# Four heads of scores side by side in the second cross-attention, and a few steps of the first one moved

### Which function is being tuned?

```python
# layer 0
q = einsum('bfd,dnh->bfnh', layernorm(x), wq) * 32 ** -0.5
k = einsum('btd,dnh->btnh', ctx, wk); v = einsum('btd,dnh->btnh', ctx, wv)
w = softmax(einsum('btnh,bfnh->bnft', k, q) + mask, axis=-1)
x = x + einsum('bfnh,nhd->bfd', einsum('bnft,btnh->bfnh', w, v), wo)
...
# layer 1: the same with biases b_Q, b_K, b_V, b_O, and no mask
scores = einsum('bhqd,bhkd->bhqk', Q, K) / sqrt(32)
attn = einsum('bhqk,bhkd->bhqd', softmax(scores), V)
x = x + attn @ W_O.T + b_O
```

### What was edited?

In layer 1 (`body_quads`) the four heads of a quad are issued pass by pass into banks 2, 3, 4, 5, and the remainder into bank 1 or 4; quad 0 of the next group is issued already at the end of the present one, and its exponentials follow there on ScalarE. Since these banks are shared with queries and shifts, `drained` waits go into `turn`, `queries` and `shifts`. In layer 0 the pairs stay; `turn_max` goes behind the projection of tile 2, and ScalarE's `high_queries(n, 3)` goes ahead of both copies of the reciprocal.

```diff
+        def quad_bank(q, j, last):
+            return bank[(2, 3, 4, 5, 1 if q == 0 or last else 4)[j]]
...
+            def quad(g, b, q, n=None, last=False):
+                G = layer * GROUPS + g
+                if q == 0:
+                    pe.wait_ge(sem("a_mh"), at(ATT, "a_mh", G, 1))
+                    pe.wait_ge(sem("o_free"), at(ATT, "o_free", G, 3))
+                    drained(G, 0)
+                else:
+                    drained(G, 5 * q - 1 if q == 1 or last else 5 * q)
+                if n is not None and q >= 2:
+                    pe.wait_ge(sem("qm_free"), at(ATT, "qm_free", layer * GROUPS + n, 10 if q == 2 else 14))
+                heads = [(j, slice(DH * j, DH * j + DH), slice(KA * j, KA * j + KA)) for j in range(4)]
+                for j, rows, cols in heads:
+                    pe.matmul(quad_bank(q, j, last)[:], kh[rows, b, q, cols], qh[rows, q, :], start=True, stop=False)
+                for j, rows, cols in heads:
+                    pe.matmul(quad_bank(q, j, last)[:], kh[rows, b, q, cols], ql[rows, q, :], start=False, stop=False)
+                for j, rows, cols in heads:
+                    pe.matmul(quad_bank(q, j, last)[:], kl[rows, b, q, 0:KA], qh[rows, q, :], start=False, stop=False)
+                for j, rows, cols in heads:
+                    pe.matmul(quad_bank(q, j, last)[:], sel[rows, j, q:q + 1].broadcast_to([DH, KA]), neg_max[rows, :],
+                              start=False, stop=True).then_inc(sem("sc_done"), 1)
...
+            def body_quads(g, b, n, bn_, nn):           # TensorE, layer 1
+                G = layer * GROUPS + g
+                if n is None:
+                    for q in range(1, QUADS):
+                        quad(g, b, q, last=True)
+                        rest(g, b, q, last=True)
+                        values(g, b, q - 1)
+                    values(g, b, QUADS - 1)
+                else:
+                    turn(n, (0, 1), G)
+                    quad(g, b, 1)
+                    turn(n, (2, 3))
+                    values(g, b, 0)
+                    queries(n, 0, before=G)
+                    rest(g, b, 1)
+                    shifts(n, bn_, 0, G)
+                    queries(n, 1)
+                    quad(g, b, 2, n)
+                    values(g, b, 1)
+                    rest(g, b, 2)
+                    shifts(n, bn_, 1, G)
+                    quad(g, b, 3, n)
+                    values(g, b, 2)
+                    queries(n, 2, before=G)
+                    rest(g, b, 3)
+                    shifts(n, bn_, 2, G)
+                    values(g, b, 3)
+                    queries(n, 3)
+                    shifts(n, bn_, 3)
+                spread_sums(g)
...
+                if n is not None:
+                    turn_max(n)
+                project_high(g, 2)
+                project_low(g, 2)
+                if n is not None:
+                    quad(n, bn_, 0)
+                    rest(n, bn_, 0)
+                project_high(g, 3)
+                project_low(g, 3)
...
             def body(g, b, n, bn_, nn):                 # TensorE, layer 0
...
                 project_low(g, 1)
+                project_high(g, 2)
+                project_low(g, 2)
                 if more:
                     turn_max(n)
-                for t in (2, 3):
-                    project_high(g, t)
-                    project_low(g, t)
+                project_high(g, 3)
+                project_low(g, 3)
...
+            def scale_values(g, n):                     # ScalarE
+                G = layer * GROUPS + g
+                if layer == 0 and n is not None:
+                    high_queries(n, 3)
+                for half in range(2):
+                    cols = slice(GW // 2 * half, GW // 2 * half + GW // 2)
+                    act.wait_ge(sem("a_rc"), at(ATT, "a_rc", G, half + 1))
+                    act.activation(rch[:, cols], rc[:, cols], ACT.Copy).then_inc(sem("a_rh"), 1)
+                    if layer == 1 and half == 0 and n is not None:
+                        high_queries(n, 3)
...
+            def body_quads(g, b, n, bn_, nn):           # ScalarE, layer 1
+                more = n is not None
+                last = not more
+                if more:
+                    feature_major(n, (0, 1))
+                exps(g, 1, (0, 1), last)
+                if more:
+                    feature_major(n, (2, 3))
+                exps(g, 1, (2, 3), last)
+                if last:
+                    exps(g, 1, (4,), last)
+                take_values(g, 0)
+                if more:
+                    high_queries(n, 0)
+                    exps(g, 1, (4,))
+                    high_queries(n, 1)
+                exps(g, 2, (0, 1, 2, 3), last)
...
+                take_values(g, 1)
+                if more:
+                    exps(g, 2, (4,))
+                exps(g, 3, (0, 1, 2, 3), last)
...
+                take_values(g, 2)
+                if more:
+                    high_queries(n, 2)
+                    exps(g, 3, (4,))
+                take_values(g, 3)
+                scale_values(g, n)
+                if more:
+                    exps(n, 0, range(5))
```

More of the change, by code:

```diff
@@ L556, in pe_att, with drained, turn @@
         def pe_att(pe, layer):
-            def turn(g, tiles):
+            def drained(G, units):
+                if layer == 0:
+                    pe.wait_ge(sem("a_ev"), at(ATT, "a_ev", G, units + 2))
+                else:
+                    pe.wait_ge(sem("p_done"), at(ATT, "p_done", G, units))
+            def turn(g, tiles, before=None):
                 G = layer * GROUPS + g
@@ L564, in turn @@
                         pe.wait_ge(sem("o_free"), at(ATT, "o_free", G, 2))
+                    if t == 0 and before is not None:
+                        drained(before, 5)
                     for c in range(C):
@@ L567, in turn, with queries @@
                     mm.then_inc(sem("a_tp"), 1)
-            def queries(g, q, chunks=range(C)):
+            def queries(g, q, chunks=range(C), before=None):
                 G = layer * GROUPS + g
@@ L575, in queries @@
                     pe.wait_ge(sem("qm_free"), at(ATT, "qm_free", G, u + 1))
+                    if before is not None and q in (0, 2):
+                        drained(before, (6, None, 16)[q])
                 for c in chunks:
@@ L580, in queries, with shifts @@
                     mm.then_inc(sem("qm_done"), 1)
-            def shifts(g, b, q):
+            def shifts(g, b, q, before=None):
                 G = layer * GROUPS + g
@@ L588, in shifts @@
                     pe.wait_ge(sem("qm_free"), at(ATT, "qm_free", G, u + 1))
+                    if before is not None and (q, t) in ((0, 0), (1, 1), (1, 2), (2, 0)):
+                        drained(before, {(0, 0): 7, (1, 1): 11, (1, 2): 12, (2, 0): 17}[q, t])
                     o = qm(u)
@@ L604, in turn_max @@
                 mm.then_inc(sem("a_mt"), 1)
[L606 to L610, removed]
             def pair(g, b, q, i, last=False):
@@ L631, in pair @@
                               start=False, stop=True).then_inc(sem("sc_done"), 1)
+            def quad(g, b, q, n=None, last=False):
[18 more added lines that the diff above has]
+                              start=False, stop=True).then_inc(sem("sc_done"), 1)
             def rest(g, b, q, last=False):
                 G = layer * GROUPS + g
-                drained(G, 5 * q + 1 if last else 5 * q + 3)
+                if layer == 0:
+                    drained(G, 5 * q + 1 if last else 5 * q + 3)
+                elif last:
+                    drained(G, 5 * q)
+                elif q > 0:
+                    drained(G, 5 * q + 3)
                 cols = slice(4 * KA, QK)
-                o = score_bank(q, 4, last)
+                o = score_bank(q, 4, last) if layer == 0 else quad_bank(q, 4, last)
                 pe.matmul(o[:], kh[:, b, q, cols], qh[:, q, :], start=True, stop=False)
@@ L710, in ahead @@
                 turn_max(g)
+                if layer == 1:
+                    quad(g, b, 0)
+                    rest(g, b, 0)
+            def body_quads(g, b, n, bn_, nn):
[6 more added lines that the diff above has]
+                    values(g, b, QUADS - 1)
+                else:
+                    turn(n, (0, 1), G)
[19 more added lines that the diff above has]
+                spread_sums(g)
+                project_high(g, 0)
+                project_high(g, 1)
+                project_low(g, 0)
+                project_low(g, 1)
+                if n is not None:
[7 more added lines that the diff above has]
+                project_low(g, 3)
             def body(g, b, n, bn_, nn):
+                if layer == 1:
+                    body_quads(g, b, n, bn_, nn)
+                    return
                 more = n is not None
@@ L793, in exps @@
                     else:
-                        act.activation(pr[:, slot, :], score_bank(q, j, last)[:], ACT.Exp).then_inc(sem("p_done"), 1)
```

(26 more changed lines are left out.)

### What does the profiler show before the change?

One profiled execution on the slowest core, in us unless ns is written; L12 is line 12 of the kernel. 1 busy time (PEld: TensorE's weight loads), 2 busy tenths in 40 slices (PEclk: granted clock), 3 DMA queues, 4 the chain that ended last, 5 costly groups with the idle time before them and its releaser, 6 DMA issues.

```text
span 2057.4 us, 25965 instructions
## 1 busy us (share of the span) xinstructions
PE 1799.0 (87%) x7070; PEld 941.5 (46%) x7071; DVE 1261.8 (61%) x2693; ACT 826.4 (40%) x1550; POOL 721.6 (35%) x656
## 2 busy tenths in 40 slices
PE   6599999999976589999998689999999987599997
PEld 4245544554443334444444345545555445444443
DVE  5867676767542979999987535544655334633343
ACT  3155445445543854454553233343333442211110
POOL 2155445544443036666667121211212023411111
PEclk9799999999987579999999889999999997599999
DMA  5100110000002199000001000000000007422220
GB/s 173 37 31 7 37 37 32 7 17 10 17 1 84 31 346 339 0 0 0 0 0 41 6 1 1 1 0 1 1 0 0 1 1 287 148 72 77 83 80 28
DMA packets 57215, 104.56 MB, mean 51 GB/s; under 512 B 14382, under 2 KB 18478, under 8 KB 55216
## 3 DMA queue, kind: packets, MB, share of 16 engines
q1 hardware_dynamic: 51456, 86.75, 12.5%
q0 software_dynamic: 5680, 16.85, 2.1%
HBM read 51.60 MB, written 53.82 MB: 51 GB/s over the span
## 4 chain that ended last, share of the span: by engine, by line
PE 64%; DVE 12%; issue 11%; POOL 6%; ACT 4%; DMA 1%; DVEq 0%; ACTq 0%; POOLq 0%; SPq 0%
PE bank L577 10%; PE bank L1590 7%; PE bank L1606 4%; DVE mtmp L903 3%; PE bank L1165 3%; PE bank L665 3%; PE bank L657 3%; PE bank L624 3%; PE bank L661 2%; PE bank L691 2%; PE bank L692 2%; PE bank L701 2%; PE bank L1149 2%; PE bank L1183 2%; PE bank L594 2%
## 5 line engine op out<-in xcount | busy, mean ns | idle before, releaser
L577 PE MATMUL bank<-xnT,wq 128*128 128x512 f32 x512 | 251.1, 625 | 4.2 <-DVE mtmp L903 1.5
L363 POOL TENSOR_TENSOR probs<-probs,mk_a 128x512 f32<-128x512 f32 x128 | 163.1, 1303 | 178.6 <-ACT probs L792 178.5
L577 PEld LDWEIGHTS bank<-xnT,wq 128*128 128x128 f32 x512 | 92.9, 195 | 124.7 <-issue 113.0
L1590 PE MATMUL bank<-w_in,mxT 128*128 x312 | 143.5, 603 | 2.1 <-DVE mxT L1656 2.1
L388 POOL TENSOR_TENSOR rcl<-rc,rch 128x256 fp32r<-128x256 f32 x32 | 23.3, 730 | 343.6 <-ACT rch L858 343.6
L657 PE MATMUL bank<-probs,va 128*32 128x512 f32 x512 | 126.9, 614 | 11.5 <-ACT probs L801 9.8
L879 DVE SCALAR_TENSOR_TENSOR ql<-bank,bq,qh 128x512 fp32r<-128x512 f32 x32 | 24.0, 751 | 180.3 <-ACT qh L777 179.3
L794 ACT ACTIVATE probs<-bank 128x512 f32<-128x512 f32 x160 | 87.8, 597 | 115.2 <-PE bank L630 87.0
L1323 DVE MATCH_REPLACE8 Wk<-m,Wk 128x512 f32<-128x512 f32 x192 | 128.3, 676 | 0.0
L792 ACT ACTIVATE probs<-bank 128x512 f32<-128x512 f32 x160 | 88.3, 596 | 92.9 <-PE bank L630 81.9
L661 PE MATMUL bank<-probs,one_a 128*32 128x512 f32 x512 | 125.2, 614 | 0.0
(11 more groups left out here) (253 smaller groups left out, 3935.3 us busy)
## 6 DMA issues: line engine op xcount, KB each, us to landing
sorted_tokens<-lb SPq DMA_DIRECT2D x3, 8514.0 KB, 48.5
x_res<-sorted_tokens SPq DMA_DIRECT2D x39, 258.0 KB, 2.7
sorted_tokens<-lb SPq DMA_DIRECT2D x1, 8772.0 KB, 57.7
x_res<-in_x SPq DMA_DIRECT2D x8, 1024.0 KB, 5.3
w_in<-in_w_in SPq DMA_DIRECT2D x8, 1024.0 KB, 15.0
w_down<-in_w_down SPq DMA_DIRECT2D x8, 512.0 KB, 15.5
mk_t<-in_mask SPq DMA_DIRECT2D x8, 308.0 KB, 2.9
wk<-in_wk SPq DMA_DIRECT2D x2, 1024.0 KB, 9.1
```

The lines of the kernel that those rows point to most:

```text
L363: pool.tensor_tensor(pr[:, u % 10, :], pr[:, u % 10, :], (mk_a if j < 4 else mk_b)[:], ALU.add)\
L577: mm = pe.matmul(qm(u)[:], wq[:, c, P * q:P * q + P], xnT[:, c, :], start=(c == 0), stop=(c == C - 1), skip_group_check=True)
L1590: mm = pe.matmul(bank[2 + j][:], txT[:, j, P * c:P * c + P], w_in_sb[:, bass.ds(e * (C * D) + c * D, D)], start=(c == 0), stop=(c == C - 1))
```

### How fast was the old version?

| what | value |
|---|---|
| median of 3 runs | 2059.72 us (2059.42 to 2060.37) |
| the profiled execution's own time, and its span | 2059.15 us, 2057.4 us |
| busy over the span: TensorE, VectorE, ScalarE, GpSimd | 87%, 61%, 40%, 35% |
| chain that ended last: TensorE, VectorE, issue | 64%, 12%, 11% |
| layer 1 attention, 1340 to 1400 us: TensorE, VectorE, ScalarE busy; granted clock | 58.34, 29.27, 20.70 us; 1.00 |
| layer 0 attention, 190 to 250 us: the same | 55.21, 42.63, 29.19 us; 0.97 |

### What happened to the run time?

New time over old: 0.9773, so faster.

The changed kernel takes 2011.8 us (median of 4 runs, 2010.48 to 2013.53) against 2059.57 us before; the ratio is 0.9773, 95% interval 0.9756 to 0.9789. Of the later runs of the kernel before, one was slow (5486.18 us) and is left out of what follows. The span of the profiled execution went from 2057.4 to 2008.7 us.

The account below looks back on a forecast made before the run. The prediction took TensorE to bound layer 1 (58.3 of 60 us busy) and summed 2059.7 - 36 + 6 - 9 - 2 = 2019 us, range 2006 to 2038 us.

Parts of the forecast that it names:

- the overlap: Layer 1 scores: four heads on separate row groups and banks cost a pass no more than two, 36 us less.
- Its way to a slower kernel: Layer 1: a pass's four weight loads not side by side, the 36 us vanish, 2074 us; chance of slower 0.02.
- new stalls: Layer 1: stalls from VectorE consuming shifts slowly, plus the shifts' later start, cost 0.8 us a group, 6 us in all.
- 2.1 us for the first three units: Layer 1: the next queries or quad want the first three shift units freed by VectorE, taking 2.1 us.
- 30 were forecast: Layer 1 over eight groups: 36 us less for the passes, with 6 us given back.
- turning the maxima later: Layer 0: 2.9 us of projection ahead of the turning hides its wait, 1.3 us x 7 = 9 us.
- the earlier high queries: Layer 0: the shifts' wait for high queries mostly stays under another name; 2 us counted as gain.
- the 41 us of the forecast: Whole kernel: the forecast gain, from 2059.7 us to 2019 us.

### Why was the forecast right, and which of its terms were not?

**The main cause.** In layer 1 TensorE is the limit (58.3 of 60 us busy before), and four heads on four separate groups of 32 rows, in four banks, take as long as two: the four passes (one for each of the four matmuls that make a head's scores) took 1.12 us for two heads before and 1.13 us for four after. A group needs them four times instead of eight; that makes 4.5 us a group and 36 us over eight groups. It was shown apart from the new order: with a matmul over all rows set between the first two and the last two heads a quad took 2.51 us and the kernel 2066.95 us; with the same matmul ahead of the four heads it took 1.28 us and the kernel 2013.19 us. The distance of two groups in layer 1 at full clock was 66.7 us and 61.6 us; those 5.1 us, 41 us over eight groups, are the price of two at a time, with the change of rows in the middle of a quad. The forecast had taken the overlap from the two heads of a pair, which started together, and a pass every 0.23 us, and had carried it from two heads to four; that step held. Its way to a slower kernel, four weight loads that don't go side by side, did not come about.

This agrees with the Trainium skill, "TensorE: Matmul & The Clock Gate", "Why this matters for your kernels": small-K matmuls laid in distinct row groups run concurrently. The same page ("The mechanism") calls matmuls strictly first in, first out in start and end. Here the measurement differs, if the kernel's order is the order of issue: with two heads issued through all four passes ahead of the other two, the third head's first matmul still ran with the first head's first one, the quad took 1.15 us, and the kernel 2006.42 us.

**What layer 1 gives back.** The forecast put new stalls at 0.8 us a group, for VectorE consumes the shifts more slowly than TensorE makes them. Measured are 1.06 us: 0.53 us where quad 3 waits for maxima, as argued, but also 0.53 us that the forecast did not name, where the transposes at the head of a group wait for the last output addition of the group before, now that scores no longer stand between that projection and them. The forecast's 2.1 us for the first three units does not include the low part that it names beside them (with 0.75 us it would be 2.8 us). In the trace after, VectorE had done the low part long before (1326.38 us), and the units followed each other after 0.60 us, four in 2.48 us from 1331.05 us on; quad 3 started at 1332.99 us. So 2.1 us was near, and the 0.8 us a group was a guess at the right size.

**What it did not count.** The queries were split in two halves with a pair between, and no longer are. Queries 0 before, from TensorE's timeline:

```profile
1340.13 1.98 PE L577 MATMUL bank<-xnT,wq 128*128 128x512 f32 x4
1342.04 0.50 PE L624 MATMUL bank<-qh,kh 32*128 32x512 f32 x2
...
1343.16 1.99 PE L577 MATMUL bank<-xnT,wq 128*128 128x512 f32 x4
1345.08 0.50 PE L624 MATMUL bank<-qh,kh 32*128 32x512 f32 x2
```

and after:

```profile
1315.40 3.70 PE L591 MATMUL bank<-xnT,wq 128*128 128x512 f32 x8
1318.54 0.80 PE L676 MATMUL bank<-qh,kh 128*128 128x512 f32 x1
```

Before, 1.91 and 1.92 us passed from the start of a half to the next work, a matmul on 32 rows; after, 3.14 us for the whole, with a matmul on 128 rows next. In the second such place of a group one half was already followed by work on 128 rows, 1.42 us later, and 3.34 us became 3.14. The two places save 0.9 us a group; the transposes, remainders and shifts in their new neighbourhood take 0.4 us more. So a group went from 65.1 to 61.2 us: -4.5 for the passes, -0.5 for the neighbourhood, +1.06 for the waits. That is 3.9 us a group, 31 us over eight, where 30 were forecast. The -33.3 us of the whole of layer 1's attention hold some 2.4 us more, from the first group: it went from 64.69 us at a granted clock of 0.91 to 58.42 us at 0.96, which no step of the forecast accounts for.

**Layer 0.** The forecast had 9 us from turning the maxima later and 2 us from the earlier high queries, 11 in all; the stretch lost 11.2 us. The sum is right and its second term is not: with the high queries put back alone, the distance of two groups stayed at 68.3 us and the kernel took 2008.83 us. The wait for them (2.4 us a group) only passed to VectorE's low part, because the last shifts want a bank that VectorE frees after its two reciprocals, whenever they begin. TensorE in the changed kernel:

```profile
287.33 0.96 PE L607 MATMUL bank<-kh,qh 128*128 128x512 f32 x3 [0.85 <-ACT qh L865]
290.12 0.49 PE L607 MATMUL bank<-kh,qh 128*128 128x512 f32 x1 [1.83 <-DVE ql L1012]
290.72 0.66 PE L610 MATMUL bank<-kh,qh 128*128 128x128 f32 x4
```

and with the high queries put back:

```profile
288.97 2.07 PE L607 MATMUL bank<-kh,qh 128*128 128x512 f32 x4 [2.48 <-ACT qh L865]
290.83 1.00 PE L610 MATMUL bank<-kh,qh 128*128 128x128 f32 x4
```

Three of the four matmuls start 1.6 us earlier, the remainder behind the fourth only 0.1 us. The step that failed is the remainder of 2 us that was left for the high queries; it was worth nothing. The turning's wait of 1.3 us a group is gone; the distance fell by 1.7 us, of which 0.4 us was not traced. So that the sum of 11 us came out is in part luck: a term of nothing was made up for by a gain that nobody forecast. With all of layer 0 put back the kernel took 2021.95 us.

**Why it came out 7 us under the 2019 forecast.** By the stretches of the two profiled executions, 3.3 us of it is layer 1, most of that in its first group, whose granted clock was higher. The other large part no edit touches: the feed-forward stretch was 5.2 us shorter in the trace after. Near its end the execution before was at the half clock for a while (granted clock 0.67 from 1110 to 1120 us):

```profile
1110.54 6.10 PE L1165 MATMUL bank<-wf,fxsT 128*128 128x512 f32 x8 [0.69 <-ACT fxsT L1212]
1118.89 3.98 PE L424 MATMUL bank<-ctxT,wk 128*128 128x154 f32 x16 [2.26 <-POOLq L402]
```

and the one after was not (1.00 from 1095 to 1105 us):

```profile
1095.57 3.70 PE L1298 MATMUL bank<-wf,fxsT 128*128 128x512 f32 x8 [0.69 <-ACT fxsT L1345]
1102.25 2.37 PE L424 MATMUL bank<-ctxT,wk 128*128 128x154 f32 x16 [2.98 <-POOLq L402]
```

The five kernels of the experiments have the same feed-forward part, and it took 541.7 to 545.9 us in them, so some 4 us of such a stretch come and go by themselves. The whole kernel before spreads likewise: of 19 later runs ten took 2051.45 to 2053.90 us, at mean granted clocks of 0.929 to 0.932, and nine took 2056.26 to 2059.72 us, all but one of them at 0.928. The runs of the changed kernel had 0.930 to 0.932. Set against the faster ten, its 2011.8 us is 40 to 42 us less (an estimate, as they ran at another time and on chips that may differ), which is the 41 us of the forecast. So much of the 7 us likely lies in the granted clock of the runs of the kernel before, and not in the change.

### What carries over to other kernels?

Where TensorE is the limit and its matmuls use 32 rows, put as many row groups as there are next to each other, each in its own bank. Here their order among themselves did not matter, but a matmul on all rows between them cost 1.23 us a quad more than the same one ahead of them (2.51 us against 1.28). What stood between them as a filler then has to be laid so that the slower reader of the shared banks keeps up, and a quarter of the gain per group (1.06 of 4.5 us) went into such waits here. A wait that ends when another engine gets to it is not shortened by feeding that engine earlier: look for what the same work waits for next.

### What did the runs show that was not expected?

- Matmuls on other rows overtook those that stand ahead of them in the program: two heads and then two heads ran in 1.15 us, as four heads side by side.
- The clock fell soon after some short stalls and not after others. In the kernel with the full-height matmul between the halves, TensorE stood 0.54 us before quad 3, and 1.4 us after it went on its passes went from 0.23 to 0.43 us apart (1.00 granted clock from 1276 to 1286 us, 0.74 from 1296 to 1306 us; the two levels are 2.4 and 1.2 GHz). The same 0.53 us before quad 3 of the next group left the clock at 1.00. The changed kernel, with the same wait, kept 1.00 from its second to its seventh distance of layer 1 (0.96 in the first). What the stall has to do with the fall is not shown.
- In the kernel before, four queries matmuls (L577) took 1.91 us to the next work where that used 32 rows, and 1.42 us where it used 128 (1302.67 to 1304.09 us). The Trainium skill, "TensorEngine Tiling (Array Packing)", "Key Properties", says that a change of tiling mode drains the engine; this agrees. A full-height matmul of 128 columns ahead of a quad cost 0.15 us.
